# Attention: an inversion 20 jobs behind the copy in place of 16, a division 44 behind in place of 30

## The edit

Two constants. The inversion of a block's sums goes from 16 to 20 jobs behind its copy, the division from 30 to 44. The store of the inverses (one job behind the inversion), their load (six behind it) and the store of the rows (one behind the division) are placed by the same constants.

```diff
-INVERT_LAG = 16
-DIVIDE_LAG = 30
+INVERT_LAG = 20
+DIVIDE_LAG = 44
```

## The computation

```python
scores = jnp.einsum('bhsd,bhtd->bhst', q, k) / math.sqrt(float(DH))
mask = jnp.tril(jnp.ones((S, S), dtype=scores.dtype))
scores = scores * mask
scores = jnp.where(scores == 0.0, -jnp.inf, scores)
attn = jax.nn.softmax(scores, axis=-1)
out = jnp.einsum('bhst,bhtd->bhsd', attn, v)
```

## The kernel as it stood

| what | value |
|---|---|
| median of 3 runs | 2110.29 us |
| the profiled execution | 2108.45 us |
| its span in the profile | 2106.7 us |
| weighing in the attention, first to last start (line 2452) | 148.4 to 1349.2 us, 0.57 us a job |
| VectorE busy in each steady stretch of 30 us (580 to 760 us) | 28.8 to 29.5 us |
| masking by VectorE (line 2511) | 1072 instructions, 1139.7 us busy |
| division on GpSimd (line 318) | 32 instructions of 1.28 us; 83.6 us idle before them for the inverses' load, 25 times |
| inversion on VectorE (line 298) | 32 instructions of 0.24 us; 5.0 us idle before them, 2 times |

### One profiled run, no edit

The page is one execution under the profiler, slowest core; times in us unless marked ns, Lnnn a source line. Parts: engine busy times, 40 slices in busy tenths (PEclk is TensorE's granted clock), DMA queues, the critical chain, the costliest instruction groups (busy, mean ns, idle before and its releaser), DMA issues. The chain is left out here.

```text
span 2106.7 us, 30045 instructions
## 1 busy us (share of the span) xinstructions
PE 1908.5 (91%) x10111; PEld 802.5 (38%) x10235; DVE 1707.1 (81%) x2498; ACT 1431.5 (68%) x1962; POOL 1021.0 (48%) x875
## 2 busy tenths in 40 slices
PE   7988999988999979999989999889999978999997
PEld 4542221221222122222222222356666544777775
DVE  6778999997999998999999999757889874444443
ACT  5768999997999988999999999646544521111111
POOL 5864655454444434444354444335665563434434
PEclk9999999999999999999999999999999978999999
DMA  6652121223311133212022011110100104544541
GB/s 212 205 170 62 51 57 36 51 58 85 71 42 42 31 82 82 56 43 45 31 82 73 24 49 31 39 49 28 51 31 11 50 31 136 124 112 102 121 110 25
DMA packets 117917, 146.82 MB, mean 70 GB/s; under 512 B 26233, under 2 KB 97746, under 8 KB 117072
## 3 DMA queue, kind: packets, MB, share of 16 engines
q1 hardware_dynamic: 103184, 130.97, 22.7%
q0 software_dynamic: 14592, 14.08, 3.7%
HBM read 105.24 MB, written 55.08 MB: 76 GB/s over the span
## 5 line engine op out<-in xcount | busy, mean ns | idle before, releaser
L2511 DVE SCALAR_TENSOR_TENSOR arena<-ps,arena 128x1024 f32<-128x1024 f32 (+1 forms) x1072 | 1139.7, 1132 | 57.3 <-ACT arena L2488 49.8
L2488 ACT ACTIVATE arena<-ps 128x1024 f32<-128x1024 f32 (+1 forms) x1207 | 1039.2, 928 | 108.8 <-PE ps L2436 96.7
L2436 PE MATMUL ps<-arena 128*128 128x512 bf16 (+3 forms) x2180 | 580.9, 367 | 98.2 <-DVE arena L2511 74.4
L2452 PE MATMUL ps<-arena,values 128*32 128x512 f32 (+3 forms) x4608 | 568.7, 571 | 24.1 <-POOL arena L2533 10.6
L2530 POOL TENSOR_SCALAR arena<-arena 128x512 f32<-128x512 f32 x135 | 259.4, 1921 | 368.8 <-ACT arena L2493 368.7
L2436 PEld LDWEIGHTS ps<-arena 128*128 128x128 bf16 x2304 | 155.0, 98 | 707.6 <-DVE arena L2511 526.9
L2272 POOL DMA_INDIRECT out<-values,slot_ids x80 | 124.1, 1551 | 213.3 <-DVE values L2138 187.1
L2452 PEld LDWEIGHTS ps<-arena,values 128*32 128x32 f32 x4608 | 94.4, 108 | 248.7 <-issue 185.5
L1836 ACT ACTIVATE arena<-ps 128x320 f32<-128x320 f32 x64 | 28.1, 440 | 227.4 <-PE ps L1658 227.4
L2533 POOL TENSOR_TENSOR arena<-arena 128x512 f32<-128x512 f32 x135 | 172.5, 1278 | 11.2
L2550 POOL TENSOR_SCALAR_AFFINE_SELECT arena<-arena 128x512 f32<-128x512 f32 (+2 forms) x142 | 80.4, 590 | 176.8 <-DVE arena L2511 176.7
(11 more groups left out here) (212 smaller groups left out, 1910.9 us busy)
## 6 DMA issues: line engine op xcount, KB each, us to landing
arena<-parts_dram SPq DMA_DIRECT2D x320, 64.0 KB, 2.3
parts_dram<-arena SPq DMA_DIRECT2D x32, 384.0 KB, 3.1
arena<-parts_dram SPq DMA_DIRECT2D x24, 512.0 KB, 7.2
arena<-in_gate_and_up SPq DMA_DIRECT2D x16, 704.0 KB, 4.2
slots_in_dram<-in_empty_slots SPq DMA_DIRECT2D x20, 520.0 KB, 4.2
arena<-slots_in_dram SPq DMA_DIRECT2D x16, 650.0 KB, 4.8
arena<-inverses_dram SPq DMA_DIRECT2D x32, 256.0 KB
attn_dram<-arena SPq DMA_DIRECT2D x32, 256.0 KB, 2.1
```

The source lines that it names most:

```text
L2436: last = pe.matmul(ps_s[:, unit.bank + i, p.at:p.at + p.width], m.k_stack[:, group.g % 2 * HG + p.head, p.kt * P:p.kt * P + P], q_stack[:, ...
L2452: last = pe.matmul(ps_o[32 * p.head:32 * p.head + 32, p.w0:p.w0 + p.width], m.values_flat[:, at:at + 32], probs[:, job.at % PROB_BANKS, p. ...
L2488: act.activation(probs[:, unit.slot:unit.slot + n], ps_s[:, unit.bank:unit.bank + n], ACT.Exp, scale=1.0 / DH ** 0.5).then_inc(exped, 1)
L2511: dve.scalar_tensor_tensor(p, ps_s[:, unit.bank:unit.bank + n], 0.0, p, ALU.not_equal, ALU.mult).then_inc(bank, 1)
```

## A guess before measuring

The prediction took VectorE's masking to bound the attention stage, with gains only where it idles. 8.5 us at 460 plus 3.5 at 760 made 12 us, taking 2110.3 to 2098 us, range 2090 to 2107.

## Timing with the edit

The kernel now needs 1.1% less time.

The changed kernel takes 2086.34 us (median; 2084.63 to 2089.36) against 2110.93 us for the kernel before, 24.6 us less: a ratio of 0.9887 with a 95% interval of 0.9875 to 0.9899. The profiled execution of after is the slowest of its four (2089.36 us, span 2087.6), so the two profiles differ by only 19.1 us of span.

A forecast was written before the change was run, and what follows sets the result against it.

The forecast's parts named there:

- VectorE sets the pace, and only its stops can be won: Attention stage: VectorE's masking is busy 29 of every 30 us; time can be won only where VectorE stands idle.
- At 460 us, 8.5 us: Change of head group, 60 us from 460: VectorE's excess idle is 10.3 us, 8.9 explained by two waits; 8.5 won.
- The division's wait was to shrink to about 1 us: GpSimd's 6.31 us wait for inverses near 460: division net 10 jobs, 5.7 us later; about 1 us may stay.
- The inversion's 4 jobs or 2.3 us: VectorE's 2.90 us wait for gathered sums near 460: inversion 4 jobs, 2.3 us later, covers most of it.
- half of 6.9, because I could not follow the chain: The 60 us from 760: VectorE's excess idle is 6.9 us, chain not followed, so half counted: 3.5 us won.
- Few more come from elsewhere: Outside the stretches at 460 and 760: few more us won, since the steady stretches are full.
- The way to the slower side: Later division among another short block's triangle masks, transfers as late: 3 us lost per head-group change, 2119 us; slower 0.05.

## Afterwards

### Why the prediction named the right waits and forecast half of the gain

The main cause of the 24.6 us (2110.9 to 2086.3) is that GpSimd hardly stands in front of its masks any more, waiting for a block's inverses (14.0 us in all in place of 83.6), and that VectorE no longer waits for a block's sums. VectorE, which sets the pace of the attention, got rid of six stops of 0.95 to 5.98 us, 20.8 us in all. The runs carry it: with the division's wait for its own inverses removed for nearly all blocks and everything else in place the kernel took 2099.8 us; with the inversion moved to 20 jobs as well it took 2092.1, against 2151.5 with the inversion at 20 and the wait left in.

- VectorE sets the pace, and only its stops can be won: right. The stretches of long blocks are equal to 0.5 us before and after, although GpSimd's waits of 2 to 4 us went from them too.
- At 460 us, 8.5 us from the inversion's wait of 2.90 and the division's of 6.31: the size was right (9.3 us), partly by luck, as neither wait went the way that was forecast.
  - The division's wait was to shrink to about 1 us, by 10 jobs net or 5.7 us. It is still 5.86 us: the inverses landed 28.8 us behind the block's copy before and 28.7 after, and GpSimd, which before had been held 6.68 us by the division ahead of it, reached this one 22.5 and 22.9 us behind the copy. The wait became harmless because the division now stands behind the triangles of the short block. And part of the old wait came from the places of the row stores, the clearing of the slots and the weights' loads: with these alone moved 14 jobs later the kernel took 2105.4 us, 5.7 less.
  - The inversion's 4 jobs or 2.3 us were to cover most of its wait. VectorE reached it only 1.05 us later behind the copy (11.75 in place of 10.70 us), where the sums had come at 13.60. What ended the wait is the gather of the sums, which SyncE issued 0.95 us behind the copy in place of 8.69, because the load of the inverses of the block ahead moved behind it in SyncE's order. This is read from the traces; no run moved the gather alone. Near 780 us the later inversion would have been enough (13.72 us behind the copy, where the sums had come at 12.14).
- At 760 us, "half of 6.9, because I could not follow the chain": this term was mis-sized. All 6.9 us came back; a wait of 9.04 us at the division and one of 2.10 at the inversion stood behind it, two waits of the same two kinds.
- "Few more come from elsewhere": the step that failed most. A third place, the first short blocks near 180 us, was not looked at. There the division of block 0 waited 8.27 us, VectorE stopped for 4.75, and the change won 5.5 us. 9.3 + 6.9 + 5.5 = 21.7, where the forecast had 12 us; so 2098 us came out, with a lower end of 2090, and 2086.3 was measured, 24.6 us less than before.
- The way to the slower side, the later division among another block's triangles, did not come about at 44. At other lags something like it did: with 28 and 38 jobs nothing was won (ratio 0.9999, 0.9989 to 1.0008), and at the change of head group near 480 us a division that waited 10.09 us stopped VectorE for 6.29 us. A larger loss came another way: the inversion alone moved 4 later, in front of an unmoved division, cost 40.5 us.

That one wait holds all that follows on its engine is seen in the kernel before at 480 us: the input of a shared mask was ready at 480.28 us, and GpSimd began it at 483.43, right behind the division that had waited. The Trainium skill ("TensorE: Matmul & The Clock Gate", section "Architectural detail: the array is 16× 32×32, not 1× 128×128") has GpSimd's queue strictly first in, first out on each of its cores; the trace agrees.

What stays open: why a division at 30 jobs hit the masks so badly with the inversion at 20, and one at 38 with it at 28 did not, was read from one block in each trace, not isolated. Near 1060 us, at the last change of head group, the short blocks' divisions waited at most 3.05 us before and nothing was won. Why they wait less there is open as well. The clearings of the slots, which stop ahead of it, are not enough to explain it: none runs before the division of block 0, which waited 8.27 us, and with clearings and row stores 14 jobs later that of block 16 still waited 9.03 us.

### What to carry to other kernels

A step that lags behind its producer is a wait planted in an in-order engine: what it costs is set not by its length alone but by what stands behind it there and by the slack of that. Before summing, look at every place where the bottleneck engine falls under its steady share (here three stretches, one of them near the stage's start), and follow each stop back; where one chain explains the first, take it as the likeliest for the others. Move the two ends of a chain of transfers together: a producer moved later in front of an unmoved consumer lost 40.5 us, while with the consumer moved it brought 7.0. And look at what a lag does to the order in which one engine issues the transfers: here it put a gather ahead of a load that waited, and the gather went out 7.7 us earlier.

### What the runs showed of the hardware

In two places of the kernel before, a small transfer landed with the large one issued just ahead of it on the same queue. The gather of the sums (8 KB) was issued 0.60 us behind a load of inverses (256 KB), both times that VectorE waited for it:

```profile
780.96 0.56 SPq L310 DMA_DIRECT2D arena<-inverses_dram  x1
781.56 0.58 SPq L292 DMA_DIRECT2D arena<-arena  x1
...
785.77 1.27 POOL L318 TENSOR_TENSOR arena<-arena 128x512 f32<-128x512 f32 x1 [9.04 <-DMA arena<-inverses_dram]
785.91 0.25 DVE L298 RECIPROCAL arena<-arena 128x16 f32<-128x16 f32 x1 [2.10 <-DMA arena<-arena]
```

The users of the two start 0.14 us apart, over 4 us after the issue; near 482 us it is 0.13 us, 4.9 us after the issue of the gather. With the inversion alone at 20 jobs the same gather stood behind an 8 KB store, and its user started 3.0 us after the issue. The Trainium skill ("DMA: Bandwidth & Descriptors", section "Queues, rings and completion order") says that each DMA engine consumes the descriptors of a queue in ring order, though a later one may finish its write first; the two landings agree with the order.

TensorE's clock fell in the stops: from 490 to 520 us the granted clock was 0.89 before, when TensorE had stood 3.02 and 5.58 us, and 1.00 after the change; it has two levels, 1.2 and 2.4 GHz. Eight weighing matmuls took 1.88 us just behind the first stop and 1.06 elsewhere, so part of a stop's cost is the slower work right behind it.
